# Keys of an attention layer moved through a DRAM scratch instead of SBUF to SBUF

### What is the reference?

```python
kx = modulated_linear(x, s, k_aff_w, k_aff_b, k_w, k_b).reshape(B, N, H, D)   # H = D = 16
q = k = v = kx
scores = jnp.einsum('bnhd,bnjd->bnhj', q, k) / math.sqrt(D)
A = jax.nn.softmax(scores, axis=-1)
out = jnp.einsum('bnhj,bnjd->bnhd', A, v).reshape(B, N, F)
return x + modulated_linear(out, s, o_aff_w, o_aff_b, o_w, o_b)
```

### Which lines change?

Units from the second on (`DIRECT = 1`) go from `kT` into a DRAM scratch with one store of 512 KB (in pieces of 512 bytes) and from there into `k_flat` with one load of 512 KB (4 KB per partition). SyncE issues both. Unit 0 keeps its eight moves, five by SyncE and three by ScalarE. ScalarE issues no key moves of other units. `kT` comes free at the end of the store. SyncE's order is written out anew: the loads of units 4 to 7 stand in its loop behind the block loads `load_k_quad` of a unit before.

```diff
-ACT_RUNS = (3, 3, 3, 3, 3, 2, 2, 2)
+DIRECT = 1
+ACT_RUNS = 3
...
+        def store_k(queue, u):
+            wait_evacuated(queue, u)
+            queue.dma_start(k_scratch[u].rearrange("g d (e c) r -> (d e) g (c r)", c=CH),
+                            kT[:, u % KBUF].rearrange("p g c r -> p g (c r)")).then_inc(k_stored[u], 16)
+
+        def load_k_flat(queue, u):
+            queue.wait_ge(k_stored[u], 16)
             if u >= CBUF:
                 queue.wait_ge(k_turn_ready, u - CBUF + 1)
                 queue.wait_ge(v_flat_ready, u - CBUF + 1)
-            for g in groups:
-                queue.dma_start(k_flat[u % CBUF][DIM * g:DIM * (g + 1)].rearrange("p h r -> p (h r)"),
-                                kT[:, u % KBUF, g].rearrange("p c r -> p (c r)")).then_inc(k_flat_loaded[u], 16)
+            queue.dma_start(k_flat[u % CBUF][:].rearrange("p h r -> p (h r)"),
+                            k_scratch[u].rearrange("g d h r -> (g d) (h r)")).then_inc(k_flat_loaded[u], 16)
...
-            move_k(sp, 0, range(GROUPS - ACT_RUNS[0]))
-            for u in range(1, UNITS - LATE):
-                move_k(sp, u, range(GROUPS - ACT_RUNS[u]))
-                if u - 1 < NBUF:
-                    load_k_quad(sp, u - 1, LOWER, k_lower_loaded)
-                    load_v_quad(sp, u - 1, LOWER, v_lower_loaded)
-            load_k_quad(sp, NBUF, LOWER, k_lower_loaded)
+            move_k(sp, 0, range(GROUPS - ACT_RUNS))
+            store_k(sp, 1)
+            load_k_quad(sp, 0, LOWER, k_lower_loaded)
+            load_v_quad(sp, 0, LOWER, v_lower_loaded)
+            load_k_flat(sp, 1)
+            store_k(sp, 2)
+            store_k(sp, 3)
+            load_k_flat(sp, 2)
+            load_k_quad(sp, 1, LOWER, k_lower_loaded)
+            load_v_quad(sp, 1, LOWER, v_lower_loaded)
+            store_k(sp, 4)
+            load_k_flat(sp, 3)
+            load_k_quad(sp, 2, LOWER, k_lower_loaded)
...
                     load_k_quad(sp, u + NBUF + 1, LOWER, k_lower_loaded)
+                if u + UNITS - LATE - 1 < UNITS:
+                    load_k_flat(sp, u + UNITS - LATE - 1)
                 if u < LATE:
-                    move_k(sp, UNITS - LATE + u, range(GROUPS - ACT_RUNS[UNITS - LATE + u]))
+                    store_k(sp, UNITS - LATE + u)
...
                 if u >= KBUF:
-                    act.wait_ge(k_flat_loaded[u - KBUF], 16 * GROUPS)
+                    wait_k_moved(act, u - KBUF)
...
-                move_last_runs(u)
+                if u == 0:
+                    move_k(act, 0, range(GROUPS - ACT_RUNS, GROUPS))
...
-                    if step % 2 == 1:
-                        move_last_runs(UNITS - LATE + step // 2)
```

More of the change, by code:

```diff
@@ L44, in build @@
     AX = mybir.AxisListType
+    k_scratch = nc.dram_tensor("k_scratch", (UNITS, GROUPS, DIM, HEADS, RUN), fp32, kind="Internal").ap()
     o_scratch = nc.dram_tensor("o_scratch", (UNITS, STRIPS, 2, HEADS, DIM, RUN), fp32, kind="Internal").ap()
@@ L141, in build @@
         k_projected = [sem(f"k_projected{c}") for c in range(CH)]
+        k_stored = [sem(f"k_stored{u}") for u in range(UNITS)]
         k_flat_loaded = [sem(f"k_flat_loaded{u}") for u in range(UNITS)]
@@ L163, in wait_o_free @@
             if u == 1:
-                queue.wait_ge(k_flat_loaded[UNITS - LATE], 16 * GROUPS)
+                wait_k_moved(queue, UNITS - LATE)
             for c in range(CH):
@@ L177, in move_last_o, with wait_evacuated, move_k @@
                                 mixed[HEADS * v:HEADS * (v + 1), LAST % 2].rearrange("p d b e k -> p (d b e k)")).then_inc(last_o_loaded, 16)
-        def move_k(queue, u, groups):
+        def wait_evacuated(queue, u):
             for c in range(CH):
                 queue.wait_ge(proj_read[c], u + 1)
+        def move_k(queue, u, groups):
+            wait_evacuated(queue, u)
+            for g in groups:
+                queue.dma_start(k_flat[u % CBUF][DIM * g:DIM * (g + 1)].rearrange("p h r -> p (h r)"),
+                                kT[:, u % KBUF, g].rearrange("p c r -> p (c r)")).then_inc(k_flat_loaded[u], 16)
+        def store_k(queue, u):
+            wait_evacuated(queue, u)
+            queue.dma_start(k_scratch[u].rearrange("g d (e c) r -> (d e) g (c r)", c=CH),
+                            kT[:, u % KBUF].rearrange("p g c r -> p g (c r)")).then_inc(k_stored[u], 16)
+        def load_k_flat(queue, u):
+            queue.wait_ge(k_stored[u], 16)
             if u >= CBUF:
@@ L184, in move_k, with wait_k_flat, wait_k_moved @@
                 queue.wait_ge(v_flat_ready, u - CBUF + 1)
-            for g in groups:
-                queue.dma_start(k_flat[u % CBUF][DIM * g:DIM * (g + 1)].rearrange("p h r -> p (h r)"),
-                                kT[:, u % KBUF, g].rearrange("p c r -> p (c r)")).then_inc(k_flat_loaded[u], 16)
+            queue.dma_start(k_flat[u % CBUF][:].rearrange("p h r -> p (h r)"),
+                            k_scratch[u].rearrange("g d h r -> (g d) (h r)")).then_inc(k_flat_loaded[u], 16)
+        def wait_k_flat(engine, u):
+            engine.wait_ge(k_flat_loaded[u], 16 * GROUPS if u < DIRECT else 16)
+        def wait_k_moved(engine, u):
+            if u < DIRECT:
+                wait_k_flat(engine, u)
+            else:
+                engine.wait_ge(k_stored[u], 16)
         LOWER, UPPER = range(0, 2), range(2, QUADS)
@@ L506, in turn_v @@
             def turn_v(u):
-                dve.wait_ge(k_flat_loaded[u], 16 * GROUPS)
+                wait_k_flat(dve, u)
                 if u > 1:
@@ L587, in turn_k @@
             def turn_k(u):
-                pool.wait_ge(k_flat_loaded[u], 16 * GROUPS)
+                wait_k_flat(pool, u)
                 if u > 1:
@@ L646, in fill @@
                 return act.activation(tile, zero[:].to_broadcast([P, size]), ACT.Copy)
-            def move_last_runs(u):
-                move_k(act, u, range(GROUPS - ACT_RUNS[u], GROUPS))
             def roots(m):
```

### What did one profiled run look like?

One profiled execution on the slowest core, in us unless ns is written; L12 is line 12 of the kernel. 1 busy time (PEld: TensorE's weight loads), 2 busy tenths in 40 slices (PEclk: granted clock), 3 DMA queues, 4 the chain that ended last, 5 costly groups with the idle time before them and its releaser, 6 DMA issues. The chain is left out here.

```text
span 126.7 us, 5476 instructions
## 1 busy us (share of the span) xinstructions
PE 106.5 (84%) x2328; PEld 76.9 (61%) x2328; DVE 84.8 (67%) x144; ACT 73.5 (58%) x119; POOL 79.6 (63%) x98
## 2 busy tenths in 40 slices
PE   0589999889576867589499999999999999999990
PEld 0555534334435353448085897888879888877860
DVE  5785587997977436999753992985966347335441
ACT  7933323661919924944399597895995685730000
POOL 8606992899217099604940994949999939558400
PEclk9999999999999999999999999999999999999999
DMA  4999747999999969844995799999399994969983
GB/s 103 343 412 420 319 100 107 123 233 224 193 205 192 206 153 264 279 100 127 289 298 125 210 243 313 179 243 321 87 323 366 270 325 167 312 219 254 375 346 134
DMA packets 25019, 30.11 MB, mean 238 GB/s; under 512 B 2736, under 2 KB 19888, under 8 KB 25008
## 3 DMA queue, kind: packets, MB, share of 16 engines
q1 hardware_dynamic: 19728, 23.75, 64.1%
q0 software_dynamic: 1536, 4.33, 14.8%
q10 hardware_dynamic: 3744, 1.90, 7.0%
HBM read 8.73 MB, written 7.86 MB: 131 GB/s over the span
## 5 line engine op out<-in xcount | busy, mean ns | idle before, releaser
L311 PE MATMUL proj<-xs,wT 128*128 128x512 f32 x64 | 32.5, 643 | 1.6 <-ACT kT L662 1.2
L592 POOL COPY k_turn<-k_flat 128x1024 f32<-128x1024 f32 x8 | 16.1, 2015 | 13.2 <-DMA k_flat<-kT 13.2
L346 PEld LDWEIGHTS banks<-v_quad,a_stat 128*32 128x32 f32 x1024 | 15.8, 108 | 13.6 <-ACT a_stat L686 11.4
L346 PE MATMUL banks<-v_quad,a_stat 128*32 128x68 f32 x1024 | 18.5, 223 | 5.3 <-ACT a_stat L686 4.1
L662 ACT ACTIVATE kT<-proj,par,demod 128x256 f32<-128x256 f32 x32 | 15.9, 564 | 10.3 <-PE proj L311 8.0
L311 PEld LDWEIGHTS proj<-xs,wT 128*128 128x128 f32 x64 | 12.1, 205 | 14.6 <-issue 14.6
L529 DVE RECIPROCAL inv_sum<-banks 128x32 f32<-128x32 f32 x16 | 5.7, 355 | 22.4 <-PE banks L346 22.4
L330 PE MATMUL score<-k_quad,k_side 128*32 128x64 f32 x1024 | 17.6, 219 | 3.4 <-issue 3.4
L686 ACT ACTIVATE a_stat<-banks,par 128x512 f32<-128x512 f32 x16 | 10.1, 684 | 16.4 <-PE banks L336 11.3
L611 POOL TENSOR_TENSOR wo<-wT,style 128x256 f32<-128x256 f32 x32 | 19.2, 630 | 0.5 <-PE proj L319 0.4
L319 PE MATMUL proj<-xs,wo 128*128 128x256 f32 x80 | 18.6, 381 | 0.0
(11 more groups left out here) (41 smaller groups left out, 115.9 us busy)
## 6 DMA issues: line engine op xcount, KB each, us to landing
xT<-x_in SPq DMA_DIRECT2D x8, 512.0 KB, 6.9
o_scratch<-mixed SPq DMA_DIRECT2D x7, 512.0 KB, 6.3
y<-xT SPq DMA_DIRECT2D x7, 512.0 KB, 5.2
k_flat<-kT SPq DMA_DIRECT2D x43, 64.0 KB, 3.6
v_quad<-v_flat SPq DMA_DIRECT2D x16, 136.0 KB, 5.4
v_quad<-v_flat POOLq DMA_DIRECT2D x16, 136.0 KB, 4.9
k_quad<-k_turn SPq DMA_DIRECT2D x16, 128.0 KB, 6.0
k_quad<-k_turn POOLq DMA_DIRECT2D x16, 128.0 KB, 5.1
```

What stands on the lines that cost most here:

```text
L311: last = pe.matmul(proj[c][:], wT[:, 0, i, c * P:(c + 1) * P], xs[:, n, i], start=(i == 0), stop=(i == CH - 1))
L346: last = pe.matmul(mix[STRIP * strip:STRIP * (strip + 1), b, m * QUADS * DE:(m + 1) * QUADS * DE], a_stat[:, beta, call].rearrange("p t h ...
L592: pool.tensor_copy(k_turn[u % 2][:], k_flat[u % CBUF][:].rearrange("p h r -> p r h")).then_inc(k_turn_ready, 1)
```

### What were the times without the change?

| what | value |
|---|---|
| median of three runs | 129.65 us (128.93 to 130.43) |
| the profiled execution's own time | 128.76 us |
| its span | 126.7 us |
| busy: PE / DVE / POOL / ACT | 106.5 / 84.8 / 79.6 / 73.5 us |
| `k_turn` copy on POOL | 8 of 2015 ns |
| `k_flat<-kT`, SyncE's queue | 43 of 64 KB, 3.6 us to landing |
| `k_flat<-kT`, ScalarE's queue | 21 of 64 KB |
| moved by DMA | 30.11 MB, mean 238 GB/s |

### What was predicted before the run?

TensorE is never idle behind 77 us; before that, ScalarE and the arrival of keys pace the mixing and scoring pass. 129.65 - 2.0 = 127.65, rounded to 127.7 us, range 124.8 to 132.0.

### Did it help?

Change in run time: +7.1%.

The changed kernel takes 138.89 us (median of four runs, 138.24 to 139.48), the kernel before, run beside it, 130.04 us: a ratio of 1.071 with a 95% interval of 1.061 to 1.081. It is slower by 7%. The profiled execution took 138.24 us, with a span of 136.2 us against 126.7.

What follows compares the result with a forecast made beforehand.

Steps and rivals of the forecast that it cites:

- the block buffers they feed come free late too; I count nothing for them: Loads from unit 4 on stand late in SyncE's order, but the block buffers come free late too: counted as nothing.
- The opening: Unit 1's load lands at 31.6, keys stand near 40 to 41 (scores began at 40.38 before); saving at 34.59 counted nothing.
- The gain: TensorE's 2.00 us idle before its step at 63.49, after ScalarE's issuing of key runs, is saved in full.
- The price of a transfer: Scratch store and load take the output's road: store lands in 6.3 us, load in 5.0 to 5.3 us.
- Nothing for the 3.7 MB: Seven more passes of 512 KB add 3.7 MB to the DMA engines: no time counted.
- The way to the slower side: Store and load each 1.5 us longer, unit 1's scores near 43.5: 132.5 us; slower by over 1% 0.33.

### Why was the prediction wrong?

It forecast 127.7 us, 2 us faster; the kernel took 138.89, 7% slower. The main cause is that the keys of units 6 and 7 come late, at 80.1 and 91.5 us (the copies before started at 73.9 and 84.1), and that GpSimd's program holds ready work behind their copies. The keys come late because two transfers in series start no earlier in SyncE's program than the single moves had: for unit 7 at 74.94 us against 74.83, and then 16.5 us to the landing in place of 9.2. TensorE stood idle for 5.51 us for output weights whose scaling waits behind unit 7's copy, and ran the projection after it in 3.75 us in place of 1.97. The two steps of the loop behind these copies lost 10.4 us, more than the 9.5 us by which the span grew. With ScalarE issuing just those two units' stores and loads, unit 7's store 7.7 us earlier and every byte still through the scratch, the kernel took 132.0 us; with unit 1 moved as before as well it took 129.98, within 1% of the kernel before. With units 5 to 7 moved as before, in SyncE's old places, it took 132.95.

- **The step that failed: "the block buffers they feed come free late too; I count nothing for them"**, said of the loads of unit 4 onwards. For the blocks there was room indeed: in the kernel before, SyncE issued the block loads of units 4 to 7 some 5.4 to 8.1 us after the copies that they read had ended. But the copy into `k_turn` is not only the keys' affair. It stands in the middle of GpSimd's in-order program, ahead of the weights (and of the sums that free `y_part`) which TensorE needs before it needs those keys. The kernel before had its weights done 0.15 us before their use, so each microsecond of a later copy went straight to the end: 7.49 later became 7.48. With the weights' scaling put ahead of that one copy TensorE's wait for the weights was gone and the kernel took 135.8 us (median of four, 132.25 to 136.56); in the one that was traced, of 136.56 us, ScalarE then waited 2.94 us for `y_part`.
- **The opening.** The prediction placed unit 1's keys at 40 to 41 us, with their load landing at 31.6, and expected no loss. The load landed a little earlier than that, but VectorE's transpose of unit 1 stood ahead of unit 0's softmax and waited for it until 30.91, and the first mixing came 3.28 us later. With unit 1 moved as before it came 3.01 earlier again, but one step on VectorE waited for unit 2; the time was 136.4 us.
- **The gain came, and was lost again.** The prediction counted 2.0 us for ScalarE's freed time at one step of the loop, and the wait of TensorE there is gone. From step 0 to step 8 the loop took 38.04 us in place of 42.47, but it had started 3.28 us later, so step 8 came 1.15 us earlier than before. With unit 1 moved as before, and thus an early start, the same eight steps took 41.70 us. The late keys then took the 1.15 us back.
- **The price of a transfer was nearly right.** 6.3 and 5.0 to 5.3 us were expected for store and load, 6.7 and 6.1 measured as medians; unit 7's took 7.3 and 8.0. What the prediction left out for the late units is that this series begins only where SyncE's program comes to it, 6.3 us after the evacuation. The six other commands between store and load added 1.2 us.
- **"Nothing for the 3.7 MB" was wrong as a rule, and still not the main cause here.** Added to the kernel before as stores that none of its work waits for, they cost 5.9%, about half of it behind unit 7's moves, which SyncE issued at 81.6 us in place of 74.8. But the changed kernel with seven eighths of its stores' bytes taken away took 138.81 us, no less than with them: its late steps lost 7.4 us against the kernel before where the changed kernel lost 10.4, and its opening was 4.2 us later, for a reason not found. What part of the price of added bytes is the DMA engines' and what part SyncE's queue stays open.
- **The way to the slower side** was named as longer transfers and unit 1's scores, at 132.5 us; it was the right road, but not the place where it ended last.

The Trainium skill, "DMA: Bandwidth & Descriptors", section "Issuing engines are not separate DMA queues", says that transfers started by different engines run on the same 16 DMA engines, and that issuing from several saves only the issuing time. The run with ScalarE issuing the stores and loads of units 6 and 7 is in keeping with the first: there they took 9.0 and 10.4 us to land (medians), no less than the 6.9 and 6.1 of the other units on SyncE's queue. It differs as to what is saved: 6.9 us of kernel time, because these transfers left a program in which other commands wait ahead of them.

### What carries over to other kernels?

Before making a producer slower or longer, list what stands behind its consumer in each in-order program, and ask when that is due, not only when the produced data is. One store and one load in place of eight moves save issuing time, but they are two links in series in a queue that also serves others. If the first link starts no earlier than the moves did, the second comes on top; here an earlier start of 7.7 us, on the engine that the change had freed, took most of the loss back.

### What did the runs show of the hardware?

Windows of the changed kernel, the first and the last behind the two holes, the middle one in the next half projection, for comparison (us; busy time of TensorE's matmuls and weight loads, VectorE, ScalarE, GpSimd; then granted clock, DMA share, GB/s):

```profile
38.90:42.20 3.30, 3.30 (x5) 0.80 (x3) 3.30 (x5) 1.78 (x3) 1.63 (x3) 0.50 1.06 334
44.90:46.70 1.80, 1.80 (x10) 0.56 (x9) 1.09 (x2) 1.80 (x4) 1.50 (x1) 1.00 0.03 9
...
96.00:99.70 3.70, 3.70 (x12) 2.52 (x13) 0.00 (x0) 0.00 (x0) 3.68 (x5) 0.50 0.77 240
```

After 6.54 and 5.51 us of idleness TensorE worked at 0.50 of its clock, the lower level of 1.2 GHz, and each time half a projection took some 1.8 us longer (3.62 against 1.88, 3.75 against 1.97). The Trainium skill, "TensorE: Matmul & The Clock Gate", section "Part 1: The HAM clock gate (the "warmup" mystery)", has these two levels and says that the idle state is the slow one; the trace agrees with 0.50 and 1.00. A wait of this length thus cost about three tenths more than it lasted (1.74 on 6.54, 1.78 on 5.51).

How long a transfer takes to land did not follow its size here. In the variant whose stores move 64 KB in place of 512, their median to landing was that of the full ones (6.7):

```profile
k_scratch<-kT SPq DMA_DIRECT2D x7, 64.0 KB, 6.6
```

But the same 64 KB took from 1.9 us (unit 1's) to 8.1. Unit 7's was issued right behind a load of 512 KB on the same queue and took 6.6; whether what stood ahead of it was the reason is not shown.

And the DMA engines' busy share did not tell how much room there was: from 24 to 92 us it was 0.93 in the changed kernel and 0.79 in the variant with small stores, which took the same time, and 0.92 in the one with ScalarE's issues, 7 us faster.
